# Delta rule: the last addition of the inverse two slots later, one turn behind a level's product, and one softplus operation moved to the unit's start

**Trace summary.** One profiled execution on the slowest core, in us unless ns is written; L12 is line 12 of the kernel. 1 busy time (PEld: TensorE's weight loads), 2 busy tenths in 40 slices (PEclk: granted clock), 3 DMA queues, 4 the chain that ended last, 5 costly groups with the idle time before them and its releaser, 6 DMA issues. The chain is left out here.

```text
span 5851.1 us, 81350 instructions
## 1 busy us (share of the span) xinstructions
PE 4834.2 (83%) x24371; PEld 3106.2 (53%) x24457; DVE 3811.5 (65%) x6395; ACT 2880.8 (49%) x5213; POOL 2115.0 (36%) x2664
## 2 busy tenths in 40 slices
PE   6788836999758999989999999999998665888857
PEld 3556623555435666666666666666666332444423
DVE  5677654322247877777787777777776245888757
ACT  5555352111025655555565565565565214777633
POOL 3455501020225545545545445545544053000100
PEclk8899977999878999999999999999999788999989
DMA  2111014244431111121111111111110034111110
GB/s 63 30 30 29 2 40 170 71 154 154 153 112 57 38 54 41 43 65 47 45 54 41 54 54 47 45 49 44 45 54 23 25 126 152 54 54 54 42 63 25
DMA packets 355941, 365.91 MB, mean 63 GB/s; under 512 B 100528, under 2 KB 253616, under 8 KB 354320
## 3 DMA queue, kind: packets, MB, share of 16 engines
q1 hardware_dynamic: 335856, 286.73, 16.5%
q0 software_dynamic: 19744, 74.99, 3.7%
HBM read 264.76 MB, written 96.86 MB: 62 GB/s over the span
## 5 line engine op out<-in xcount | busy, mean ns | idle before, releaser
L1915 POOL TENSOR_TENSOR delta_rule_suffix<-delta_rule_suffix,delta_rule_prefix 128x256 f32<-128x256 f32 x448 | 498.3, 1112 | 1093.6 <-ACT delta_rule_prefix L2011 844.3
L2292 PE MATMUL delta_rule_level<-delta_rule_qk_second,delta_rule_k_first 128*128 128x128 f32 x3072 | 449.3, 292 | 111.6 <-DVE delta_rule_L_small L2103 105.9
L2292 PEld LDWEIGHTS delta_rule_level<-delta_rule_qk_second,delta_rule_k_first 128*128 128x128 f32 x3072 | 401.6, 202 | 165.1 <-DVE delta_rule_qk_second L2114 116.3
L2268 PE MATMUL delta_rule_proj<-delta_rule_hT,delta_rule_w_qkv 128*128 128x512 f32 x1024 | 466.6, 599 | 0.0
L311 POOL TENSOR_TENSOR scan_hc<-scan_hs,scan_c_rows 128x512 f32<-128x512 f32 x256 | 334.7, 1313 | 283.8 <-DVE scan_hs L478 266.1
L478 DVE TENSOR_TENSOR_SCAN scan_hs<-scan_decay,scan_inp 128x512 f32<-128x512 f32 x256 | 308.3, 1215 | 196.3 <-PE scan_inp L540 92.2
L2114 DVE TENSOR_TENSOR delta_rule_qk_second<-delta_rule_qk,delta_rule_prefix 128x512 f32<-128x512 f32 x448 | 370.8, 828 | 47.9 <-issue 12.7
L2172 DVE TENSOR_TENSOR delta_rule_prefix<-delta_rule_prefix 128x256 f32<-128x256 f32 x448 | 304.6, 680 | 114.8 <-PE delta_rule_level L2280 58.4
L2119 DVE SCALAR_TENSOR_TENSOR delta_rule_qk<-delta_rule_proj,delta_rule_conv_w,delta_rule_qk 128x511 f32<-128x511 f32 (+2 forms) x384 | 287.3, 748 | 124.4 <-ACT delta_rule_qk L1990 104.3
L1906 POOL TENSOR_TENSOR delta_rule_k_first<-delta_rule_qk,delta_rule_suffix 128x256 f32<-128x256 f32 x384 | 304.4, 793 | 139.2 <-PE delta_rule_level L2280 93.6
L2784 DVE TENSOR_REDUCE attend_top<-attend_scores 128x1 f32<-128x512 f32 x512 | 327.1, 680 | 42.2 <-DMA delta_rule_inv_beta<-beta_dram 42.2
(11 more groups left out here) (472 smaller groups left out, 11298.7 us busy)
## 6 DMA issues: line engine op xcount, KB each, us to landing
parts_dram<-qkv_parts POOLq DMA_DIRECT2D x64, 512.0 KB, 10.5
moe_w_d<-in_w_down SPq DMA_DIRECT2D x39, 512.0 KB, 4.4
scan_c_rows<-bc_dram SPq DMA_DIRECT2D x64, 256.0 KB, 3.5
delta_rule_w_qkv<-in_kda_wq SPq DMA_DIRECT2D x64, 256.0 KB
delta_rule_w_qkv<-in_kda_wk SPq DMA_DIRECT2D x64, 256.0 KB
delta_rule_w_qkv<-in_kda_wv SPq DMA_DIRECT2D x64, 256.0 KB
delta_rule_inv_beta<-beta_dram SPq DMA_DIRECT2D x64, 256.0 KB, 4.1
delta_rule_w_o<-in_kda_wo SPq DMA_DIRECT2D x64, 256.0 KB, 5.1
```

What stands on the lines that cost most here:

```text
L1915: pool.tensor_tensor(first, first, whole_second, ALU.mult).then_inc(suffix_done, 1)
L2268: last = pe.matmul(to, w_qkv[p][:, i, k, :], hT[:, b % 2, k, :], start=(k == 0), stop=(k == DT - 1))
L2292: last = pe.matmul(level_ps[(i + 1) % 2][:, c, :], left, qk_second[:, i % 2, :, c * CHUNK // 2:(c + 1) * CHUNK // 2], start=True, stop=True)
```

**Starting point.**

| | before |
|---|---|
| time, median of 3 | 5854.55 us (5823.76 to 5856.55) |
| profiled execution | 5852.71 us, span 5851.1 us |
| busy over the span | TensorE 83%, VectorE 65%, ScalarE 49%, GpSimd 36% |
| delta rule, from 1790 to 4570 us | TensorE 2535.79 of 2780 us, VectorE 2103.84, ScalarE 1591.59, GpSimd 1417.93; granted clock 0.96 |
| within it, 2500 to 3500 us | TensorE busy 916.76 us, VectorE 766.05, ScalarE 575.52, GpSimd 512.73; granted clock 0.97 |

**Task.**

```python
g = jax.nn.softplus(x @ Wfa @ Wfb + dt_bias).reshape(b, t, H, K)
g = -jnp.exp(A_log)[None, None, :, None] * g
...
def step(S, inp):
    qt, kt, vt, gt, bt = inp
    S = S * jnp.exp(gt)[..., None]
    vd = (vt - jnp.einsum('bhkv,bhk->bhv', S, kt)) * bt[..., None]
    S = S + kt[..., None] * vd[:, :, None, :]
    return (S, jnp.einsum('bhkv,bhk->bhv', S, qt))
...
o = o * lax.rsqrt(var + EPS) * o_norm_w * jax.nn.sigmoid(gate)
return o.reshape(b, t, D) @ Wo
```

**Modification.** The addition of the inverse's second term into X (the step `ADD` of slot 19) is issued by VectorE in slot 21, that is behind level 4 (slot 20) and not before it. The turn of the first half (`TURN_FIRST`) goes from slot 21 to slot 23, behind the product of level 5 in slot 22. The corner's turned product goes from slot 23 to 24 and the output projection's product from slot 23 to 24 too; the order between these two and level 6 stays as it was, since tail precedes late and late precedes front in a slot. In the softplus, max(z, 0) is taken in slot 0 into `e`, so that slot 4 has two VectorE operations and not three.

```diff
@@ -1714,7 +1714,7 @@
         CONV_SLOTS, SILU_SLOTS = (1, 2), (1, 3)
         V_PROJ_SLOT, V_OUT_SLOT, CONV_V_SLOTS = 3, 4, (6, 6, 7)
         SILU_V_SLOT, V_TURN_SLOT, V_COPY_SLOT = 4, 6, 10
-        SQUARE_SLOT, NORM_SLOT, LN_SLOT, EXP_SLOT, GATED_SLOT, OUT_SLOT, ADD_SLOT = 12, 13, 20, 20, 26, 23, 26
+        SQUARE_SLOT, NORM_SLOT, LN_SLOT, EXP_SLOT, GATED_SLOT, OUT_SLOT, ADD_SLOT = 12, 13, 20, 20, 26, 24, 26
         VD_COPY_SLOTS = (1, 4, 6, 10)
         RHS_SLOTS, STATE_SLOTS, KEY_SLOT, SOFTPLUS_SLOT = (0, 3, 6, 8), (2, 5, 7), 8, 4
 
@@ -1729,9 +1729,10 @@
                  (17, "W", "RT", "W", SUB, 3, 0),
                  (17, "R2T", "R", "RT", COPY_A, 3, 0),
                  (19, "W", "R2T", "W", ADD, 4, 1),
-                 (21, TURN_FIRST, None, None, COPY_A, 4, 2),
-                 (23, CORNER_T, None, None, COPY_A, 5, 2),
+                 (23, TURN_FIRST, None, None, COPY_A, 4, 2),
+                 (24, CORNER_T, None, None, COPY_A, 5, 2),
                  (25, CORNER, None, None, COPY_A, 6, 2)]
+        ADD_LAG = 2
         NS = len(steps)
         NC = sum(s[4] == COPY_A for s in steps)
         NV = NS - NC
@@ -2127,6 +2128,9 @@
                         dve.tensor_scalar(u1[:], e[:], 1.0, None, ALU.add).then_inc(u1_done, 1)
                         dve.drain()
                         dve.scalar_tensor_tensor(e[:], u1[:], 1.0, e[:], ALU.subtract, ALU.subtract)
+                        dve.drain()
+                        dve.wait_ge(bank_read[0], 3 * n + 1)
+                        dve.scalar_tensor_tensor(e[:], z[:], 0.0, e[:], ALU.max, ALU.subtract)
                     elif slot in CONV_SLOTS:
                         i = CONV_SLOTS.index(slot)
                         dve.wait_ge(first_tap, 2 * n + i + 1)
@@ -2148,9 +2152,7 @@
                         dve.wait_ge(ln_done, n + 1)
                         dve.scalar_tensor_tensor(lnu[:], u1[:], 1.0, lnu[:], ALU.is_gt, ALU.mult)
                         dve.drain()
-                        dve.tensor_tensor(lnu[:], lnu[:], e[:], ALU.subtract)
-                        dve.drain()
-                        dve.scalar_tensor_tensor(lnu[:], z[:], 0.0, lnu[:], ALU.max, ALU.add).then_inc(softplus_done, 1)
+                        dve.tensor_tensor(lnu[:], lnu[:], e[:], ALU.add).then_inc(softplus_done, 1)
                     elif slot == KEY_SLOT:
                         dve.wait_ge(k_scale_done, n + 1)
                         dve.tensor_tensor(qk[p][:, 1, :], qk[p][:, 1, :], k_scale[:], ALU.mult).then_inc(k_normed, 1)
@@ -2198,7 +2200,7 @@
                 def late(slot, n):
                     p = n % 2
                     for i, (at, name, left, right, by, _, _) in enumerate(steps):
-                        if at == slot and by != COPY_A:
+                        if by != COPY_A and slot == at + (ADD_LAG if by == ADD else 0):
                             dve.wait_ge(inv_done, NS * n + i + 1)
                             dve.tensor_tensor(X[p][:], X[p][:], inv_ps[i % 2][:],
                                               ALU.add if by == ADD else ALU.subtract).then_inc(inv_added, 1)
```

**Estimate beforehand.** The prediction took TensorE's wait ahead of level 5's product to bound the delta rule. Saving 1.0 us in some 60 units gives 60 us; less a few for units with other waits, it forecast 5797 us, between 5770 and 5832 us.

**After the run.** The kernel now needs 1.2% less time.

| | before | after |
|---|---|---|
| time, median | 5855.55 us (5823.76 to 5859.66, 4 runs) | 5782.44 us (5772.05 to 5785.87, 4 runs) |
| ratio | | 0.9884, 95% interval 0.9853 to 0.9915 |
| profiled execution | 5852.71 us, span 5851.1 us | 5772.05 us, span 5770.4 us |
| first to last forget gate's product (63 periods) | 1704.81 to 4458.33, 2753.5 us | 1704.49 to 4381.07, 2676.6 us |

The kernel is 1.2% faster, and nearly the whole of it lies in the delta rule: its 63 periods got 76.9 us shorter in the profiled executions, which differ by 80.7 us. A period is here the time from one forget gate's product (TensorE's first in a unit's slot 0) to the next.

What follows compares the result with a forecast made beforehand.

Steps and rivals of the forecast that it cites:

- Which wait bounds the part: Delta rule: level 5's product on TensorE waits 1.59 us per unit for VectorE's level 3 copies, because of the addition.
- The prefix starts 1.45 us earlier: VectorE, level 4: with the addition moved behind level 4's copies, the prefix starts about 1.45 us earlier.
- Level 5's product starts earlier by as much: TensorE, level 5: its product stays 2.03 us behind the prefix, so it also starts about 1.45 us earlier.
- The turn costs its time again: TensorE, between level 5 and output projection: the first half's turn no longer fills the gap and costs its 0.38 us.
- The maximum fits a gap: VectorE, before the first convolution: the softplus's maximum, about 0.69 us, goes into a 1.31 us idle wait for ScalarE.
- the saving in slot 4 counts as nothing: Slot 4: the softplus operation saved there counts as nothing, since the state's chain through TensorE sets the pace.
- The way to the other side: Addition holds level 5 and maximum the convolutions, 0.7 us each, in other units: 5880 us; slower by over 1%, chance 0.05.

**Why the prediction was right, and where its sum was not.**

**The main cause.** The change takes 73 us off 5855.55 by two effects of one thing: TensorE's gap ahead of level 5's product is shorter. Per period at full clock it saves 0.5 us (42.65 to 42.14), 32 us in 63 periods. What is left of the 76.9 us that the profiled executions differ by in this part, 45 us, is the clock's, by subtraction: in the kernel before, the granted clock fell from 1.00 to 0.50 behind that gap in 27 of 56 periods and cost about 1.6 us each time, and in the profiled execution of the changed kernel it never falls there. (Falls earlier in the period, behind the waits of the state's chain, went from 14 to 19 and gave a little back.) A second count agrees: TensorE's busy time in the 63 periods fell by 36 us (2508.64 to 2472.59), although a full-clock period holds 0.17 us more of it (39.28 to 39.45), 11 us in all, so that the clock's part of the busy time is 47 us. With six needless products put into the gap of the kernel before, and nothing else changed, the period at full clock stayed at 42.60 to 42.71 us, all of the falls behind the gap went, and the kernel took 5808.19 us against 5854.52. With a needless VectorE operation that lengthened the wait to 2.00 us in the changed kernel, such falls came back in 28 of 56 periods and it took 5912.10 us.

**Which wait bounds the part: right at full clock.** The prediction took level 5's product, held by VectorE's copies of level 3, for the place where time is to be won, and said that the addition ahead of level 4's prefix makes that wait. In the changed kernel the wait went from 1.59 to 0.96 us each, and with nothing but the turn put back in its old place, where it waits for the late addition, nothing was gained at full clock (42.67 us a period).

**The prefix starts 1.45 us earlier: right. Level 5's product starts earlier by as much: wrong, 0.99 us.** Measured from level 4's product, the prefix moved by 1.42 us, from 0.98 us behind its start to 0.44 us ahead of it (3172.45 against 3172.89). Level 5's product moved from 3.01 to 2.02 us behind it. The prediction carried over the 2.03 us from prefix to product as a constant. But at its new place the prefix runs beside GpSimd's k_first and takes 0.86 us, not 0.42, so product follows prefix by 2.46 us. In both kernels a prefix update with no GpSimd operation beside it takes 0.42 to 0.43 us (106 of them between 2000 and 4300 us before, 108 after). Of those that begin while a GpSimd operation runs, 155 and 163 take longer, up to 1.34 us. The Trainium skill, in "SBUF — State Buffer", section "SBUF: two separate sides", says that VectorE and GpSimd take turns on one pair of ports whenever a VectorE operation with two operands in SBUF meets a GpSimd one that reads SBUF, and that the second waits for the first to end. The traces agree in the main: the prefix that starts at 3172.45 ends at 3173.31, 0.28 us behind the end of k_first, and all the lengthened ones end 0.28 us behind their GpSimd operation. That is less than the 0.42 us of a whole update, so by these records, in which GpSimd's ends are rough, the second is not held to the very end of the first. They differ once more: where a needless maximum on 128x512 began 0.65 us ahead of a k_first, both took longer (1.11 and 1.05 us), the first one too.

**The turn costs its time again: right, 0.43 us, and 0.1 us more.** From level 5's product to the output projection TensorE needs 1.40 us and not 0.97. The projection up to the corner's product takes 3.63 and not 3.53 us. The rows tell why (PEld is a weight load; the first two are of the kernel before, the others of the one after):

```profile
3525.67 0.30 PEld L2383 LDWEIGHTS delta_rule_seq<-delta_rule_w_o,delta_rule_o_kept 128*128 128x128 f32 x2
3525.78 3.60 PE L2383 MATMUL delta_rule_seq<-delta_rule_w_o,delta_rule_o_kept 128*128 128x512 f32 x8
...
3176.31 0.30 PEld L2385 LDWEIGHTS delta_rule_seq<-delta_rule_w_o,delta_rule_o_kept 128*128 128x128 f32 x2
3176.31 3.70 PE L2385 MATMUL delta_rule_seq<-delta_rule_w_o,delta_rule_o_kept 128*128 128x512 f32 x8
```

Behind level 5's product the projection's first weight load begins 0.11 us ahead of its product, and behind the turn's 64x64 products both begin at once. It is so in every trace taken: at full clock 3.63 us in the three kernels that have the turn in front of the projection, 3.53 us in the three that have it ahead of level 5. So the sum at full clock is 0.99 - 0.43 - 0.10 = 0.46 us, and not 1.0.

**The maximum fits a gap and the saving in slot 4 counts as nothing: right within 0.1 us.** In every second period the state's chain ran 0.11 us later before the change. With the softplus put back as it was the period at full clock was 42.32 on average and 42.14 us in turn, so the part is worth 0.09 us a period, some 6 us in all. With the 0.46 us above that makes 0.55, near the 0.51 us that the full-clock periods show.

**The term that was missing: the clock.** The prediction counted 60 us of waiting and nothing for TensorE's clock, though the profile before had it at 0.97 in the stretch that it read. That term measured 45 us. The prediction's 5797 us, with 5782.44 measured, came from a wait's saving counted at about twice its size (60 us for 32) and a clock's gain not counted at all: right in direction and range, and in the sum partly by luck. The Trainium skill, in "TensorE: Matmul & The Clock Gate", section "What's actually happening", says that the array's clock depends on how busy TensorE has lately been. The rows agree: around the gap ahead of such a fall TensorE was busy 1.36 and 1.04 of 2 us, and filling this one gap was enough to end the falls behind it.

**The way to the other side** (the moved operations would hold level 5 and the convolutions in other kinds of units) didn't come: the full-clock periods went from 42.60 and 42.70 us in turn to 42.14 in both kinds.

**A long gap alone does not bring a fall.** With the turn put back ahead of level 5 TensorE's gap was as long as before the change, 1.69 us in one wait, and yet the profiled execution had 5 falls behind it and not 27. The Trainium skill, in "TensorE: Matmul & The Clock Gate", section "What's actually happening", also says that the monitor of TensorE's activity keeps a rhythm of its own, which doesn't start anew with the kernel. The traces agree: in each of them all stretches of the granted clock begin on one evenly spaced grid, to within 3 ns. In the kernel before 26 of the 27 falls behind the gap came where level 5's product started at 0.70 to 0.97 of the way from one moment of the grid to the next, in 26 of the 31 periods in which it did. With the turn put back the period of 42.67 us brought level 5 there in 3 of 56 periods, and all 3 had a fall. The changed kernel, with a gap of 0.96 us, came there 21 times and the kernel with the filled gap 18 times, both without a fall. So the shorter gap ended the falls, and not a luckier place on the grid.

**What stays open.** Ten executions with the turn put back ran from 5803.20 to 5865.34 us. That they meet the grid at different places would explain it, but only one of them was profiled. The stretch from 0.70 to 0.97 was read off the trace of the kernel before; the other traces bear it out (with the wait lengthened to 2.00 us 26 of 26 such periods had a fall, and 2 of the 30 others), but no run was made to test it. Gaps between 0.96 and 1.59 us were not tried either.

**What to carry to other kernels.**

When TensorE is nearly always busy in a stage (91% here) and its granted clock is below 1.00 there, look in short stretches at what it did just ahead of each fall: a repeated wait of 1.6 us can cost as much again in clock as in waiting, and products that fill it can pay without being needed. How many falls such a wait brings also hangs on how the kernel's period meets the clock's own grid, so one profile may show few by chance. Before an elementwise operation is moved, look at what GpSimd does at its new place, since its duration is not a constant of the operation (0.42 us became 0.86 here). And where two engines wait for each other in program order, move both ends: here the late addition without the late turn was worth nothing at full clock.

**What the runs showed of the hardware.**

Needless work on the busiest engine made the kernel 0.9% faster: six unused products in TensorE's gap took 1.54 us of its busy time in each full-clock period, and the kernel took 46 us less in all. A VectorE operation and a GpSimd one that overlap can both get longer: the added 128x512 maximum took 1.11 us beside a k_first of 1.05 us, where such operations take 0.69 and 0.72 us alone (GpSimd's durations are rough in such a profile). The clock of TensorE changes on a grid of its own, so two kernels with gaps of the same length can differ in their falls, 27 against 5. And the time goes with the number of falls where the full-clock period is the same: at 42.6 to 42.7 us the profiled executions of three kernels had 41, 17 and 10 falls in all and took 5852.71, 5820.53 and 5814.94 us.
